# Softmax without dividing P: a denominator on every partition of O, in an attention pipeline one step shorter

## The edit

P is left as the exponentials give it: ScalarE no longer accumulates row sums and GpSimd no longer multiplies P. Four more matmuls per tile, with a block of ones as weights, sum P over the keys and put a head's denominators on all 32 partitions of that head's O, so that O and the denominators lie in one PSUM bank in the same layout. VectorE takes the reciprocal of that 128 x 128 block, ScalarE saves O unnormalised, and GpSimd multiplies the two. The stages behind the exponentials lag one step less. The normalised tiles 3 and 7 to 11 move from VectorE to GpSimd. The order of stages within a step, the last steps of VectorE, the place where the transposed second weights are saved, some filler matmuls and one PSUM bank change with it. New semaphores and tiles that only take part in this are left out below.

```diff
 NORM_BY_SCALAR = (QTILES - 4, QTILES - 3, QTILES - 2)
-NORM_BY_VECTOR = (3, 7, 8, 9, 10, 11, QTILES - 1)
+NORM_BY_VECTOR = (QTILES - 1,)
 LAST = QTILES - 1
 WARM_B = 5
-WARM_D = (3, 2)
-WARM_E = (2, 2, 3)
+WARM_D = 3
+WARM_E = (0, 2, 3)
 WARM_F = (10, 9, 1)
...
           ("v", 2, "scalar", 2), ("k", 2, "scalar", 4), ("v", 3, "vector", 5), ("q", 2, "vector", 7),
-          ("q", 3, "vector", 6), ("q", 4, "vector", 5), ("k", 3, "vector", 7)]
+          ("q", 3, "vector", 6), ("q", 4, "vector", 7), ("k", 3, "vector", 7)]
 BEFORE_SCORES = 10
...
         probt = view(arena_e, 0, [2, 4, 128])
-        sums = sb("sums", [128, 2, 4])
-        rden = sb("rden", [128, 2, 4])
         ot = sb("ot", [128, 2, 128])
+        o_raw = sb("o_raw", [128, 2, 128])
+        den_inv = sb("den_inv", [128, 2, 128])
...
             return PS[:, 5, 0:128]
+
+        def den_bank():
+
+            return PS[:, 5, 128:256]
...
-            def divide(i):
-                pool.wait_ge(rden_done, i + 1)
-                pool.tensor_tensor(prob[:, i % 3, :, :], prob[:, i % 3, :, :], rden[:, i % 2, :].rearrange("p (n a) -> p n a", a=1).to_broadcast([128, 4, KEYS]), ALU.mult).then_inc(p_divided, 1)
-
             def normalise_tile(n):
...
                 pool.wait_ge(norm_step, i + 1)
-                normalise_tile(a)
...
-            for step in range(QTILES + 4):
-                if 1 <= step <= QTILES:
-                    divide(step - 1)
-                if 3 <= step <= 4:
-                    round_w2(step - 3)
-                i = step - 4
+            def divide_o(i):
+                pool.wait_ge(o_saved, i + 1)
+                pool.wait_ge(den_inverted, i + 1)
+                if i >= 2:
+                    pool.wait_ge(h1_ready, i - 1)
+                pool.tensor_tensor(ot[:, i % 2, :], o_raw[:, i % 2, :], den_inv[:, i % 2, :], ALU.mult).then_inc(o_divided, 1)
+
+            for step in range(QTILES + 3):
+                if 2 <= step <= 3:
+                    round_w2(step - 2)
+                if 0 <= step - 2 < QTILES:
+                    divide_o(step - 2)
+                i = step - 3
                 if 0 <= i < SHORT_NORM and i % 2:
                     normalise_pair(i)
+                    normalise_tile(i - 1)
+                if 2 <= i <= SHORT_NORM and i % 2 == 0:
+                    normalise_tile(i - 1)
                 if i >= SHORT_NORM:
                     deviation(i)
-                if i >= 2 and i % 2 == 0 and i <= SHORT_NORM:
-                    normalise_tile(i - 1)
+                    if i not in NORM_BY_SCALAR and i not in NORM_BY_VECTOR:
+                        pool.wait_ge(norm_step, norm_steps(i))
+                        normalise_tile(i)
...
                     pe.wait_ge(xln_by_vector, 1 + NORM_BY_VECTOR.index(i))
-                elif i < SHORT_NORM:
-                    pe.wait_ge(xln_ready, sum(n not in NORM_BY_VECTOR for n in range(i + 1)))
+                elif i not in NORM_BY_SCALAR:
+                    pe.wait_ge(xln_ready, i + 1)
                 else:
...
             def transpose_p(i):
-                pe.wait_ge(p_divided, i + 1)
+                pe.wait_ge(p_ready, 4 * (i + 1))
                 if i >= 1:
...
             def project(i):
-                pe.wait_ge(ot_saved, i + 1)
+                pe.wait_ge(o_divided, i + 1)
                 pe.matmul(h1_bank(), ot[:, i % 2, :], wout[:, :], start=(i < FULL), stop=True, skip_group_check=True).then_inc(h1_ready, 1)
...
                 if i >= 1:
-                    pe.wait_ge(ot_saved, i)
+                    pe.wait_ge(o_saved, i)
+                    pe.wait_ge(den_inverted, i)
                 for s in range(2):
                     for h in range(HEADS):
                         mm = pe.matmul(o_bank()[HP * h:HP * (h + 1), 64 * s:64 * (s + 1)], vk[:, window(2 * i + s), HP * h:HP * (h + 1)],
                                        probt[:, i % 2, 2 * (h // 2) + s, 64 * (h % 2):64 * (h % 2 + 1)], start=True, stop=True, skip_group_check=True)
+                for h in range(HEADS):
+                    mm = pe.matmul(den_bank()[HP * h:HP * (h + 1), :], ones[:, 0:HP],
+                                   probt[:, i % 2, 2 * (h // 2):2 * (h // 2) + 2, 64 * (h % 2):64 * (h % 2 + 1)], start=True, stop=True, skip_group_check=True)
                 mm.then_inc(o_ready, 1)
...
-            for step in range(QTILES + 7):
+            for step in range(QTILES + 6):
                 if 1 <= step <= 3:
                     spread(BEFORE_SCORES + step - 1)
-                if 2 <= step <= 3:
+                if 1 <= step <= 3:
                     score(step)
-                    if step == 2:
-                        pe.wait_ge(spread_by_scalar, taken_by("scalar", len(SPREAD)))
-                        keep_clock(4, WARM_D[0])
-                    else:
-                        pe.wait_ge(spread_by_vector, taken_by("vector", len(SPREAD) - 1))
+                if step == 1:
+                    pe.wait_ge(spread_by_scalar, taken_by("scalar", len(SPREAD)))
+                    keep_clock(4, WARM_D)
+                if step == 2:
+                    pe.wait_ge(spread_by_vector, taken_by("vector", BEFORE_SCORES - 1))
+                if step == 3:
+                    pe.wait_ge(spread_by_vector, taken_by("vector", BEFORE_SCORES + 1))
                 if step == 4:
                     pe.wait_ge(spread_by_vector, taken_by("vector", len(SPREAD)))
-                stages = ((residual, 4), (score, 0), (project, 4), (weigh_values, 3), (transpose_x, 7), (transpose_p, 2))
+                stages = ((residual, 3), (score, 0), (weigh_values, 2), (project, 3), (transpose_x, 6), (transpose_p, 1))
                 if step == QTILES:
-                    stages = ((residual, 4), (project, 4), (weigh_values, 3), (transpose_p, 2), (transpose_x, 7))
-                if step == QTILES + 1:
-                    stages = ((residual, 4), (project, 4), (transpose_p, 2), (weigh_values, 3), (transpose_x, 7))
+                    stages = ((transpose_p, 1), (residual, 3), (project, 3), (weigh_values, 2), (transpose_x, 6))
                 for stage, lag in stages:
-                    if 0 <= step - lag < QTILES and not (stage is score and 2 <= step <= 3):
+                    if 0 <= step - lag < QTILES and not (stage is score and 1 <= step <= 3):
                         stage(step - lag)
-                if step == QTILES + 1:
+                if step == QTILES + 2:
                     transpose_w2()
...
                         act.wait_ge(pt_ready, i - 2)
-                    if i >= 2:
-                        act.wait_ge(rden_done, i - 1)
                 for n in parts:
                     act.wait_ge(s_taken, 4 * i + n + 1)
-                    act.activation(prob[:, i % 3, n, :], biased[:, i % 2, n, :], ACT.Exp, bias=negmax[:, i % 2, n:n + 1], scale=-1.0,
-                                   accum_out=sums[:, i % 2, n:n + 1]).then_inc(p_ready, 1)
+                    act.activation(prob[:, i % 3, n, :], biased[:, i % 2, n, :], ACT.Exp, bias=negmax[:, i % 2, n:n + 1], scale=-1.0).then_inc(p_ready, 1)
...
                 act.wait_ge(o_ready, i + 1)
+                act.wait_ge(den_inverted, i + 1)
                 if i >= 2:
-                    act.wait_ge(h1_ready, i - 1)
-                act.activation(ot[:, i % 2, :], o_bank(), ACT.Copy).then_inc(ot_saved, 1)
+                    act.wait_ge(o_divided, i - 1)
+                act.activation(o_raw[:, i % 2, :], o_bank(), ACT.Copy).then_inc(o_saved, 1)
...
-            for step in range(QTILES + 5):
-                if step == QTILES + 4:
-                    act.activation(warm[:, 0:1], eps_ln[:, :], ACT.Sqrt)
-                for stage, lag in ((save_h1, 4), (save_o, 3), (exponentials_01, 0), (save_pt, 2), (exponentials_23, 0), (normalise_by_scalar, 5)):
+            for step in range(QTILES + 3):
+                for stage, lag in ((exponentials_01, 0), (save_h1, 3), (exponentials_23, 0), (save_o, 2), (save_pt, 1), (normalise_by_scalar, 4)):
                     if 0 <= step - lag < QTILES:
                         stage(step - lag)
-                if step == QTILES + 2:
-                    save_w2()
+            save_w2()
+            act.activation(warm[:, 0:1], eps_ln[:, :], ACT.Sqrt)
...
-            def denominators(i):
-                dve.wait_ge(p_ready, 4 * (i + 1))
+            def invert_den(i):
+                dve.wait_ge(o_ready, i + 1)
                 if i >= 2:
-                    dve.wait_ge(p_divided, i - 1)
-                dve.reciprocal(rden[:, i % 2, :], sums[:, i % 2, :]).then_inc(rden_done, 1)
+                    dve.wait_ge(o_divided, i - 1)
+                dve.reciprocal(den_inv[:, i % 2, :], den_bank()).then_inc(den_inverted, 1)
...
             for step in range(LAST):
+                for stage, lag in ((bias_and_max, 0), (invert_den, 2), (add_embedding, 3), (weight_extras, 1), (stats2, 3), (normalise2, 4), (save_xt, 6), (extrema, 7)):
```

(30 more changed lines are left out.)

## The program it belongs to

```python
def _neighborhood_attention_2d(xs, qkv_w, qkv_b, rpb, proj_w, proj_b):
    ...
    q = q * dh ** (-0.5)
    sh = _window_starts(H, k)
    sw = _window_starts(W, k)
    off = jnp.arange(k)
    idx_h = sh[:, None] + off[None, :]
    idx_w = sw[:, None] + off[None, :]
    kk = kmat[:, idx_h][:, :, :, idx_w]
    vv = vmat[:, idx_h][:, :, :, idx_w]
    logits = jnp.einsum('nhwd,nhawbd->nhwab', q, kk)
    ...
    logits = logits + bias
    attn = jax.nn.softmax(logits.reshape(nh, H, W, k * k), axis=-1).reshape(nh, H, W, k, k)
    out = jnp.einsum('nhwab,nhawbd->nhwd', attn, vv)
    out = out.transpose(1, 2, 0, 3).reshape(H, W, D)
    return out @ proj_w.T + proj_b
...
h = h + _L0_attn_ref(_layernorm(h, axis=-1), ...)
h = h + _L0_ffn_ref(_layernorm(h, axis=-1), ...)
```

## Baseline

| | us |
|---|---|
| median of 3 runs | 139.91 (139.77 to 139.95) |
| the profiled execution's own time | 140.04 |
| span of its trace | 138.3 |

### One profiled run, no edit

How to read it: one execution, slowest core, us unless ns; L and a number is a source line. 1 busy time by engine, 2 the same in 40 slices (tenths; PEclk the granted TensorE clock), 3 DMA queues, 4 the chain that set the end, 5 groups by cost and what they waited for, 6 DMA issues and landing times.

```text
span 138.3 us, 3469 instructions
## 1 busy us (share of the span) xinstructions
PE 113.1 (82%) x1184; PEld 84.6 (61%) x1184; DVE 111.7 (81%) x442; ACT 84.7 (61%) x247; POOL 65.9 (48%) x107
## 2 busy tenths in 40 slices
PE   6879998999969898899999898869969969993000
PEld 6468897568555564567676687766423967892000
DVE  3056777785799997989999869799999977787891
ACT  4001225794388998969999679413999719700390
POOL 6011175204933989999866844049950016900000
PEclk9999999999999999999999999999999999999555
DMA  4899999600000000000000000000000000000067
GB/s 128 239 280 395 306 225 236 232 0 0 5 2 2 5 0 7 0 0 5 5 5 0 0 5 0 0 7 0 0 0 0 0 0 5 0 0 0 0 206 242
DMA packets 4756, 8.78 MB, mean 64 GB/s; under 512 B 539, under 2 KB 3067, under 8 KB 4740
## 3 DMA queue, kind: packets, MB, share of 16 engines
q1 hardware_dynamic: 4452, 8.18, 20.2%
q10 hardware_dynamic: 288, 0.39, 0.8%
HBM read 7.03 MB, written 1.55 MB: 62 GB/s over the span
## 4 chain that ended last, share of the span: by engine, by line
DVE 36%; PE 24%; POOL 13%; ACT 11%; issue 7%; DMA 5%; SPq 1%; ACTq 1%; POOLq 1%; DVEq 0%
DVE hmaxs L1344 8%; POOL arena_b L517 6%; DMA arena_a<-in_patches 5%; ACT arena_b L962 4%; PE PS L897 3%; POOL xln L524 2%; DVE arena_a L1169 2%; ACT arena_a L1026 2%; PE PS L722 2%; PE PS L784 2%; DVE bn L1060 2%; DVE ymins L1388 2%; PE PS L758 2%; PE PS L636 2%; ACT std L925 2%
## 5 line engine op out<-in xcount | busy, mean ns | idle before, releaser
L962 ACT ACTIVATE arena_b<-arena_a,negmax 128x128 f32<-128x128 f32 x64 | 24.9, 392 | 3.5 <-DVE negmax L1169 3.4
L517 POOL TENSOR_TENSOR arena_b<-arena_b,rden 128x512 f32<-128x512 f32 x16 | 17.1, 1070 | 7.0 <-DVE rden L1181 6.8
L620 PE MATMUL PS<-ones 128*128 128x128 f32 x120 | 16.5, 290 | 1.4 <-POOL spread L461 1.1
L636 PE MATMUL PS<-wp_sb,arena_a 128*128 128x192 f32 (+1 forms) x84 | 15.5, 336 | 1.3 <-DMA arena_a<-in_patches 1.3
L620 PEld LDWEIGHTS PS<-ones 128*128 128x128 f32 x120 | 15.2, 203 | 2.1 <-POOL spread L461 1.1
L1169 DVE CUSTOM_DVE_ANT_0 arena_a<-PS,arena_g 128x128 f32<-128x128 f32 x64 | 14.8, 284 | 1.7 <-PE PS L758 1.3
L1026 ACT ACTIVATE arena_a<-PS,w_sb,gscale 128x512 f32<-128x512 f32 (+3 forms) x15 | 13.9, 1030 | 2.5 <-PE PS L867 2.5
L636 PEld LDWEIGHTS PS<-wp_sb,arena_a 128*128 128x128 f32 (+1 forms) x84 | 12.8, 178 | 3.2 <-issue 1.8
L565 POOL TENSOR_SCALAR arena_h<-arena_c,xsc,xs 96x512 f16<-96x512 f32 (+1 forms) x5 | 10.3, 2073 | 6.8 <-DVE xs L1315 6.8
L1344 DVE TENSOR_REDUCE hmaxs<-arena_a 128x1 f32<-128x1024 f32 (+5 forms) x9 | 13.4, 1539 | 0.1
L925 ACT ACTIVATE std<-mv,eps_ln 128x1 f32<-128x1 f32 (+2 forms) x8 | 2.4, 294 | 16.7 <-DVE mv L1062 16.7
(11 more groups left out here) (215 smaller groups left out, 263.0 us busy)
## 6 DMA issues: line engine op xcount, KB each, us to landing
arena_a<-in_patches SPq DMA_DIRECT2D x6, 384.0 KB, 8.9
out<-arena_c SPq DMA_DIRECT2D x4, 288.0 KB, 2.3
arena_g<-in_rpb SPq DMA_DIRECT2D x1, 640.0 KB, 17.5
w_sb<-in_w SPq DMA_DIRECT2D x1, 579.0 KB, 18.5
arena_f<-in_w SPq DMA_DIRECT2D x1, 576.0 KB, 14.5
arena_g<-in_w1t SPq DMA_DIRECT2D x1, 576.0 KB, 16.4
hid_sb<-in_hid SPq DMA_DIRECT2D x1, 545.5 KB, 9.2
arena_b<-in_ids SPq DMA_DIRECT2D x1, 385.0 KB, 12.5
```

Of the source, the lines that this page charges most:

```text
L517: pool.tensor_tensor(prob[:, i % 3, :, :], prob[:, i % 3, :, :], rden[:, i % 2, :].rearrange("p (n a) -> p n a", a=1).to_broadcast([128, 4 ...
L620: pe.matmul(PS[:, bank, 0:128], ones[:, :], ones[:, :], start=True, stop=True)
L636: mm = pe.matmul(PS[0:r, bank, 0:EMB], patch_sb[:, at + r * k:at + r * (k + 1)], wp_sb[:, k, :], start=(k == 0), stop=(k == PK - 1))
L962: act.activation(prob[:, i % 3, n, :], biased[:, i % 2, n, :], ACT.Exp, bias=negmax[:, i % 2, n:n + 1], scale=-1.0, accum_out=sums[:, i % ...
```

## A guess before measuring

The prediction took VectorE's step, 2.94 us a tile against 2.37 before, to bound attention. Its terms, 7.4 us over 13 tiles, -1 for the first steps and +0.5 for the drain, made 139.9 + 6.9, about 146.8 us, between 143.0 and 150.0.

## On the chip

Run time went up by 11.0%.

| | before | changed |
|---|---|---|
| median, us | 139.84 (139.03 to 139.95, 4 runs) | 155.88 (154.30 to 157.76, 4 runs) |
| ratio | 1 | 1.110, 95% interval 1.1057 to 1.1143 |
| span of the trace, us | 138.3 | 153.6 |

The change makes the kernel slower by 11%, about 9 us more than forecast. Run again beside the experiments, the kernel before had medians of 140.31 and 140.04 us.

The account below looks back on a forecast made before the run.

Parts of the forecast that it names:

- The price of the wide reciprocal: On VectorE, the reciprocal grows from 4 to 128 columns: 6.2 ns a column, about 0.94 us, 0.77 us more.
- VectorE sets the pace at about 2.94 us a tile: In attention, VectorE's step becomes 2.17 + 0.77 = 2.94 us, the longest of all engines.
- The pace before of 2.37 us a tile: In attention before the change, GpSimd's multiplications of tiles 1 to 14 lie 30.75 us apart, 2.37 us a tile.
- The sum over the loop, 7.4 us less 1 us for the first steps: In attention, 13 tiles times (2.94 - 2.37) add 7.4 us, with -1 for the first few steps.
- The first few steps cost less, put at -1 us: At the pipeline's start, there are no transposed tiles to store yet, so these steps cost less: -1 us.
- The drain at +0.5 us: In the last steps, VectorE saves about a step, but last reciprocals, O's saving, multiplication and projection run in series: +0.5.
- Slower: For the whole kernel, the change was predicted to lengthen the time, to 146.8 us, with chance 0.90.
- The range of 143 to 150 us: For the whole changed kernel, the predicted time of 146.8 us was put between 143.0 and 150.0 us.

## Looking back

### Why the prediction was wrong: the fill and the drain cost far more, and the pace before was miscounted

The changed kernel took 155.38 us against 140.04, 15.3 more. The runs split it so:

| part of the change | us | read from |
|---|---|---|
| the last query and key blocks copied at the end of VectorE's step, not at its start, with TensorE's clock | 4.8 | 155.38 to 150.56 with that order alone put back |
| the 128 x 128 reciprocal against a copy of the same block | 4.4 | 147.75 to 143.32 with the copy, both orders put right |
| the reciprocal of tile 13 behind the statistics of tile 12 in the drain, with TensorE's clock | 2.8 | 150.56 to 147.75 with that order put right too |
| not separated further | 3.3 | 143.32 against 140.04 |

So no single part is most of it. The largest is the order of the copies in the fill, the first steps of the pipeline; together with the order in the drain, its last steps, it makes 7.6 us, half of the loss, and the reciprocal is the next. The split depends on what is put back first. In the drain either remedy does most of the work: it took 17.53 us as changed, 14.52 with both orders put right, 13.94 with the copy and the order as changed, and 13.53 with both.

- **The price of the wide reciprocal: right.** The prediction scaled it by columns between 170 ns for 4 and 1342 ns for 192, to 0.94 us. It measured 950 ns; a copy of the same block took 284. The Trainium skill, "VectorE: DVE Perf Modes", under "First, the fixed hardware budget", says that the reciprocal runs as an iterated divide in the pipe; by these numbers the trace agrees that it is no ordinary pass.
- **VectorE sets the pace at about 2.94 us a tile: near.** Tiles 6 to 15 took 27.45 us, 3.05 each, and VectorE was busy for 27.05 of them.
- **The pace before of 2.37 us a tile: wrong, a miscount.** The prediction divided 30.75 us, from GpSimd's multiplication of P at 44.85 us to that at 75.60, by 13 tiles, taking the first for tile 1. GpSimd's timeline of the kernel before shows that it is the third, tile 2:

```profile
39.81 1.04 POOL L517 TENSOR_TENSOR arena_b<-arena_b,rden 128x512 f32<-128x512 f32 x1 [1.67 <-DVE rden L1181]
41.99 1.04 POOL L517 TENSOR_TENSOR arena_b<-arena_b,rden 128x512 f32<-128x512 f32 x1 [1.14 <-DVE rden L1181]
44.85 1.04 POOL L517 TENSOR_TENSOR arena_b<-arena_b,rden 128x512 f32<-128x512 f32 x1 [1.81 <-DVE rden L1181]
```

So 12 tiles lie between, 2.56 us each, close to TensorE's repeat of 2.52 us. The same sum with 2.56 gives 13 times 0.38, 4.9 us in place of 7.4, and about 144.3 us in all.
- **The sum over the loop, 7.4 us less 1 us for the first steps: right in its total, by luck.** With both orders put right, tiles 2 to 15 took 39.98 us against 33.60 before, 6.4 us more, as summed. But only 2.8 us of it came in tiles 6 to 15, which already took 2.74 us each before; 3.6 us came in tiles 2 to 6, which had taken 2.23.
- **The first few steps cost less, put at -1 us: the step that failed.** The prediction took these steps as cheap since they have no transposed tiles to store, and never asked who waits for the copies of the last query and key blocks. The change moves those copies behind the reciprocal and the weights' maxima and puts two blocks in one PSUM bank. TensorE then waited 2.40 us for VectorE and VectorE 1.51 us for TensorE in one step, and the next step went alike. Tiles 2 to 6 took 17.00 us against 8.91 before; with that order alone put back, 12.52.
- **The drain at +0.5 us: wrong too.** From the last tile's bias to the first reduction behind attention it took 17.53 us against 13.10, 4.4 more. With TensorE's idle time filled by matmuls, which held its clock at 1.00, it took 15.49, so the half clock was about 2 us; with the reciprocal of tile 13 moved ahead of the statistics and the clock whole, 14.52, still 1.4 more than before. With the copy too it took 13.53, so 1.0 of the 1.4 is the reciprocal; the last 0.4 was not isolated.
- **The clock was not in the prediction at all.** TensorE's granted clock fell to 0.50 behind idle times of 2.40 and 2.17 us, and its matmuls then took longer (a tile's scores 1.13 us at 0.50, 0.67 at 1.00). The Trainium skill, "TensorE: Matmul & The Clock Gate", under "What's actually happening", tells of the same two levels, the lower one behind idleness; the trace agrees. Yet in the fill the waits came first: filler in the first wait left the next tile's bias where it was (46.34 against 46.20 us), and with the clock still at 1.00 tile 2 to tile 3 took 4.98 us, against 3.50 with the order of the copies put back. How the rest of the 4.8 us splits between turns and clock is not shown.
- **Slower was right, by the wrong margin.** The range of 143 to 150 us holds the kernel with both orders put right (147.75 us). As the pace before was miscounted, that says little for the sum.

What stays open is the last 3.3 us. Of them 2.2 lie in the fill, where GpSimd's first multiplication of O comes behind a rounding of weights and TensorE waits 0.98 us for it. Neither that nor the cost of the four extra matmuls was isolated.

### What to carry to other kernels

Price a moved line by who waits for it, not by its own duration: three copies of 0.55 to 0.66 us, moved to the end of their engine's step (one of them behind 2 us of other work), cost 4.8 us here because another engine needed them to start the next tile, and the two then took turns. In a software pipeline, cost the fill and the drain step by step as well as the steady step, and ask where TensorE would idle, since here it paid again afterwards at half clock. Count the tiles between two rows from the first one on before dividing. And when sums are broadcast before they are inverted, the inversion is paid for every column: 4 columns took 170 ns, 128 took 950.

### What the runs showed of the hardware that was not expected

In the changed kernel TensorE's granted clock fell to 0.50 behind idle times of 2.40 and 2.17 us, and it was not back at 1.00 for about 10 us (46 to 57 us and 91 to 101 us), though TensorE was busy for 4.00 of 4.00 us from 52 to 56. A single long wait is not needed: in the kernel before with a wide reciprocal added, the clock fell to 0.50 at about 44 us, and TensorE's longest wait from 34 us up to there was 1.09 us; it was busy for 2.17 of the 4 us from 40 to 44. Nor is the loss certain: with both orders put right TensorE was busy for only 2.45 of the 4 us from 84 to 88, with a wait of 1.55 us, and the profiled execution, of 147.65 us, kept 1.00 throughout, while two other executions of the same kernel had a mean granted clock of 0.944 and 0.930 against its 0.964 and took 150.12 and 150.86 us.
